# Ids of three groups loaded compactly and spread by TensorE, in a DLRM tower with pairwise interactions

**Profiler page.** The page is one execution under the profiler, slowest core; times in us unless marked ns, Lnnn a source line. Parts: engine busy times, 40 slices in busy tenths (PEclk is TensorE's granted clock), DMA queues, the critical chain, the costliest instruction groups (busy, mean ns, idle before and its releaser), DMA issues.

```text
span 122.5 us, 3394 instructions; the slowest of 8 cores (119.1 to 124.2 us)
## 1 busy us (share of the span) xinstructions
PE 107.2 (87%) x1488; PEld 59.1 (48%) x1488; DVE 83.4 (68%) x95; ACT 53.1 (43%) x59; POOL 38.0 (31%) x36
## 2 busy tenths in 40 slices
PE   6939969989780499999999999999999999999691
PEld 4514434545340225465555555544555565458570
DVE  1069992899900836935978878896999999842201
ACT  2169898779990009989999211000000000011110
POOL 0620898334421444641633442533330000000000
PEclk9995999999999555799999999999999999999999
DMA  3999999999999999810000000000000000000000
GB/s 50 269 201 292 346 229 338 362 187 303 225 173 209 160 323 388 294 39 16 5 11 11 5 11 5 11 5 16 5 5 5 0 0 5 3 5 0 0 0 0
DMA packets 5846, 13.83 MB, mean 113 GB/s; under 512 B 1480, under 2 KB 2632, under 8 KB 5576
## 3 DMA queue, kind: packets, MB, share of 16 engines
q1 hardware_dynamic: 4368, 12.55, 37.6%
q0 software_dynamic: 1024, 0.53, 2.7%
q10 hardware_dynamic: 440, 0.55, 1.9%
HBM read 13.62 MB, written 0.00 MB: 111 GB/s over the span
## 4 chain that ended last, share of the span: by engine, by line
PE 76%; ACT 8%; issue 8%; DMA 5%; DVE 2%; SPq 0%; DVEq 0%; ACTq 0%
PE t_ps L430 27%; PE h_ps L479 21%; PE picked_ps L419 15%; DMA wide<-in_pick_ids 5%; ACT hot L285 5%; PE t_ps L434 5%; PE t_ps L553 3%; ACT hot L288 2%; PE t_ps L516 2%; PE t_ps L419 2%; DVE hid L403 1%; PE t_ps L531 1%; DVE ln_rstd L399 0%; DVE hid L405 0%; PE t_ps L524 0%
## 5 line engine op out<-in xcount | busy, mean ns | idle before, releaser
L361 DVE TENSOR_TENSOR u<-t_ps,x_cols 128x1024 f32<-128x1024 f32 x50 | 58.0, 1212 | 11.4 <-PE t_ps L430 5.8
L235 POOL DMA_INDIRECT x_rows<-in_table,index x32 | 37.8, 1183 | 52.0 <-DMA x_rows<-in_table,index 25.9
L430 PE MATMUL t_ps<-x_cols,w_sb 32*128 32x256 f32 x360 | 35.6, 419 | 6.1 <-issue 5.2
L430 PEld LDWEIGHTS t_ps<-x_cols,w_sb 32*128 32x128 f32 x360 | 21.8, 191 | 20.3 <-issue 15.7
L285 ACT ACTIVATE hot<-wide,early_sb 128x1024 f32<-128x1024 int32 x22 | 25.0, 1138 | 14.2 <-DMA wide<-in_pick_ids 13.0
L419 PE MATMUL picked_ps<-hot,tables_sb 128*32 128x256 f32 x368 | 25.2, 402 | 3.2 <-DVE hot L342 2.2
L479 PE MATMUL h_ps<-u,dw 128*16 128x256 f32 x400 | 27.9, 394 | 0.0
L342 DVE TENSOR_SCALAR hot<-wide,early_sb 128x1024 f32<-128x1024 int32 x32 | 21.9, 753 | 6.6 <-DMA wide<-in_pick_ids 6.6
L288 ACT ACTIVATE hot<-hot 128x1024 f32<-128x1024 f32 x22 | 23.3, 1059 | 0.7
L419 PEld LDWEIGHTS picked_ps<-hot,tables_sb 128*32 128x32 f32 x368 | 13.0, 115 | 14.4 <-issue 6.7
L479 PEld LDWEIGHTS h_ps<-u,dw 128*16 128x16 f32 x400 | 9.9, 98 | 14.9 <-issue 6.9
(11 more groups left out here) (35 smaller groups left out, 19.5 us busy)
## 6 DMA issues: line engine op xcount, KB each, us to landing
wide<-in_pick_ids SPq DMA_DIRECT2D x6, 512.0 KB, 7.4
tables_sb<-in_pick_tables SPq DMA_DIRECT2D x6, 320.0 KB, 27.6
dw<-in_dense_w SPq DMA_DIRECT2D x4, 304.0 KB
w_sb<-in_w_pairs SPq DMA_DIRECT2D x1, 1216.0 KB
tables_sb<-in_pick_tables SPq DMA_DIRECT2D x4, 256.0 KB, 10.9
w_sb<-in_w_pairs SPq DMA_DIRECT2D x1, 960.0 KB
w_sb<-in_w_pairs SPq DMA_DIRECT2D x1, 704.0 KB
consts_sb<-in_consts SPq DMA_DIRECT2D x1, 562.0 KB
```

What stands on the lines that cost most here:

```text
L235: pool.indirect_dma_start(x_rows[:, j, n, :], None, table, bass.IndirectOffsetOnAxis(ap=index[:, j, n:n + 1], axis=0),).then_inc(gathered[ ...
L361: nc.vector.tensor_tensor(u[:, n % U_RING], t_ps[:, bank:bank + 2], x.to_broadcast([128, 2, 2, PER_CORE]), ALU.mult).then_inc(u_ok, 1)
L430: return nc.tensor.matmul(t_ps[:, bank, k, :], w_sb[rows, at:at + ROW], x_cols[rows, a, :], start=True, stop=True)
```

**Old kernel.**

| what | value |
|---|---|
| time, median of 3 runs | 127.65 us (127.33 to 128.59) |
| the profiled execution's own time | 126.63 us |
| span on the page | 122.5 us (cores 119.1 to 124.2) |
| PE, DVE, ACT, POOL busy | 107.2, 83.4, 53.1, 38.0 us |
| moved by DMA | 13.83 MB |

**Computes.**

```python
e = stack([tbl_f[ids[:, f]] for f in range(40)], axis=1)     # 2048 x 40 x 32, float32
idx_i, idx_j = all 780 pairs of fields
t = einsum('bpe,pef->bpf', e[:, idx_i], W)                   # W: 780 x 32 x 32
p = einsum('bpf,bpf->bp', t, e[:, idx_j])
h = p @ dense_w + dense_b                                    # 780 -> 16
z = layernorm(h, eps=1e-3) * gamma + beta
h = concatenate([z, dense_ctx], axis=1)                      # 32 wide
h = maximum(h @ W_top1 + b_top1, 0)                          # 512
h = maximum(h @ W_top2 + b_top2, 0)                          # 256
y = h @ W_top3
```

**Patch.** The ids of picked groups 0, 1 and 2 come in one load of 128 KB: a tensor of 128 x 256 that holds each of the twelve fields' ids in one partition, and zeros elsewhere. VectorE converts it to float, and TensorE copies a row to all 128 partitions by a matmul of one row group (32 partitions), whose weights are 1 in that row; ScalarE and VectorE move the result from PSUM to `wide`. The six picked groups stand at places 0, 1, 2, 4, 6, 8 instead of 0, 1, 2, 3, 5, 7. In the load queue the ids and table of group 3 come ahead of most of W, and those of groups 4 and 5 ahead of W's later parts. VectorE now makes 30 blocks instead of 32, ScalarE 24 instead of 22, in another order, and five start-up matmuls become two.

```diff
 QUARTER = PER_CORE // QUARTERS
-KINDS = "PPPPGPGPGG"
+KINDS = "PPPGPGPGPG"
 PICK_S = [s for s in range(GROUPS) if KINDS[s] == "P"]
...
 BLOCKS = [(g, v) for g in range(PG) for v in range(PICK_V[g])]
-MAKERS = ("VVAVVVAV", "VVAVAVVV", "VVAVVAVV",
-          "AVVVVVVAAV", "VVVAVAVVAV", "AAAAAAAAAA")
+MAKERS = ("VVVAVAVV", "AVVVVVVA", "VVVVVAAV",
+          "VVVVVAAVAA", "VVAVVVVAAA", "AAAAAAAAAA")
 TURNS = PER_CORE // 32
...
 FIRST = [min(n for n, p in enumerate(PAIRS) if s in p[1:]) // 2 for s in range(GROUPS)]
-PICKED_BY = [16, 27, 34, 37, 37, 44, 46, 49, 49, 51, 51, 54, 54, 54, 54, 54, 54, 54, 54, 54, 54, 54, 54, 54, 54]
-VECTOR_AT = [0, 0, 0, 0, 0, 0, 0, 0, 0, 0, 0, 0, 0, 0, 0, 0, 0, 0, 0, 1, 1, 1, 1, 1, 1, 2, 2, 2, 4, 4, 4, 4]
+PICKED_BY = [16, 28, 32, 33, 39, 42, 42, 44, 44, 45, 45, 51, 51, 51, 52, 54, 54, 54, 54, 54, 54, 54, 54, 54, 54]
+VECTOR_AT = [0, 0, 0, 0, 0, 0, 0, 0, 0, 0, 0, 0, 0, 0, 0, 0, 0, 0, 0, 0, 0, 0, 0, 0, 3, 3, 3, 3, 3, 3]
 DIAG = ((((0, 0), (0, 1), (0, 2), (1, 3)), ((3, 0), (2, 1), (2, 2), (2, 3))),
...
 T_BANKS = 6
+SPREAD = 3
+SPREAD_AT = (0, 4, 10)
 U_RING = 8
...
 LAST_SLOT_LATER = [(0, 0), (0, 1), (0, 2), (1, 0), (1, 1), (0, 3), (1, 2), (1, 3)]
-WARM_START = 5
+WARM_START = 2
 KEEP_WARM = (1, 5)
...
     return sum(m % AHEAD == k % AHEAD for m in range(i + 1))
+def spread_bank(g, r):
+    return 2 * (g % 2) + r // 2
+def spread_row(g, r):
+    return 2 * (g // 2) + r % 2
 def half_at(n):
...
     return sum(maker(*b) == maker(g, v) for b in BLOCKS[:block_no(g, v) + 1])
-def tower(nc, ids, pick_ids, pick_tables, early, dense_ctx, table, w_pairs, dense_w, consts, w2, out):
+def tower(nc, ids, first_ids, pick_ids, pick_tables, early, dense_ctx, table, w_pairs, dense_w, consts, w2, out):
     ctx = ExitStack()
...
         index = sb("index", [128, GG, TURNS], I32)
-        early_sb = sb("early_sb", [128, GG + 4 * V_MAX])
+        early_sb = sb("early_sb", [128, GG + 4 * V_MAX + SLOTS])
+        ids_raw = sb("ids_raw", [128, PER_CORE], I32)
+        ids_row = sb("ids_row", [128, PER_CORE])
         x_rows = sb("x_rows", [128, GG, TURNS, EMB])
...
         base = early_sb[:, 0:GG]
+        def only_row(g, r):
+            rows = slice(32 * spread_bank(g, r), 32 * spread_bank(g, r) + 32)
+            at = GG + 4 * V_MAX + spread_row(g, r)
+            return early_sb[rows, at:at + 1].to_broadcast([32, 128]), ids_row[rows, :]
         def row_of(g, v, sign):
...
             return t_ps[:, M1 + m, 0, :]
-        index_in, early_in = sem("index_in"), sem("early_in")
+        def spread_ps(g, half):
+            bank = 2 * (g % 2) + half
+            return t_ps[:, bank, :, :].rearrange("p k n -> p (k n)")
+        index_in, early_in, ids_in = sem("index_in"), sem("early_in"), sem("ids_in")
+        ids_ok, spread_mm, spread_act, spread_dve = sem("ids_ok"), sem("spread_mm"), sem("spread_act"), sem("spread_dve")
         gathered = [sem(f"gathered{k}") for k in range(AHEAD)]
...
             return (pick_ok, PICK_S.index(s) + 1) if KINDS[s] == "P" else (cols_ok, GATHER_S.index(s) + 1)
+        def wait_wide(engine, g):
+            if g < SPREAD:
+                engine.wait_ge(spread_act, act_spreads(g))
+                engine.wait_ge(spread_dve, min(g + 1, 2))
+            else:
+                engine.wait_ge(wide_in[g], 16)
+        def act_spreads(g):
+            return sum(1 if n < 2 else 2 for n in range(g + 1))
         def load_wide(queue, g):
...
             sp.dma_start(index[:, :, :], ids).then_inc(index_in, 16)
-            load_wide(sp, 0)
-            load_wide(sp, 1)
+            sp.dma_start(ids_raw[:, :], first_ids).then_inc(ids_in, 16)
             load_table(sp, 1)
-            load_wide(sp, 2)
             load_table(sp, 2)
             load_w(0)
+            for g in range(SPREAD, WIDE_RING):
+                load_wide(sp, g)
+                load_table(sp, g)
+            load_w(1)
             load_dw(slice(0, DW_EARLY), dw_in)
-            load_w(1)
-            load_wide(sp, 3)
-            load_table(sp, 3)
-            load_w(2)
-            for g in (4, 5):
+            for g in range(WIDE_RING, PG):
                 sp.wait_ge(hot_used, PICK_AT[g - WIDE_RING + 1])
...
                 load_table(sp, g)
-                if g == 4:
-                    load_w(3)
-                    load_dw(slice(DW_EARLY, None), dw_late_in)
+                if g == WIDE_RING:
+                    load_w(2)
+            load_dw(slice(DW_EARLY, None), dw_late_in)
+            load_w(3)
             sp.dma_start(known[:, :], dense_ctx).then_inc(dense_in, 16)
...
                 n = block_no(g, v)
-                act.wait_ge(wide_in[g], 16)
+                wait_wide(act, g)
                 if n >= HOT_RING:
...
             act.wait_ge(early_in, 16)
-            copied = 0
+            def spread_out(g):
+                for half in range(1 if g < 2 else 2):
+                    act.wait_ge(spread_mm, 2 * g + half + 1)
+                    nc.scalar.activation(wide[:, g, 2 * half * PER_CORE:2 * (half + 1) * PER_CORE], spread_ps(g, half), ACT.Copy)\
+                      .then_inc(spread_act, 1)
+            copied = spread = 0
             for g, v in BLOCKS:
...
                     continue
+                while spread < SPREAD and block_no(g, v) >= SPREAD_AT[spread]:
+                    spread_out(spread)
+                    spread += 1
                 while copied < PG and block_no(g, v) >= PICK_AT[copied + 1] + 4:
...
                 n = block_no(g, v)
-                dve.wait_ge(wide_in[g], 16)
+                wait_wide(dve, g)
                 if n >= HOT_RING:
...
             nc.vector.memset(h_ps[:, 0, :], 0.0).then_inc(zeroed, 1)
+            dve.wait_ge(ids_in, 16)
+            nc.vector.tensor_copy(ids_row[:, :], ids_raw[:, :]).then_inc(ids_ok, 1)
             dve.wait_ge(early_in, 16)
...
                   .then_inc(index_ok, 1)
+            def spread_out(g):
+                dve.wait_ge(spread_mm, 2 * g + 2)
+                nc.vector.tensor_copy(wide[:, g, 2 * PER_CORE:], spread_ps(g, 1)).then_inc(spread_dve, 1)
+            spread = 0
             for d in range(DUOS):
                 for at, b in zip(VECTOR_AT, [b for b in BLOCKS if maker(*b) == "V"]):
+                    while at == d and spread < 2 and block_no(*b) >= SPREAD_AT[spread]:
+                        spread_out(spread)
+                        spread += 1
                     if at == d:
...
                 nc.tensor.matmul(t_ps[:, 0, 0, :], hid1[:, 0, 0:128], hid1[:, 0, :], start=True, stop=True)
+            def spread_ids(g):
+                for r in range(SLOTS):
+                    weights, rows = only_row(g, r)
+                    part = nc.tensor.matmul(t_ps[:, spread_bank(g, r), r % 2, :], weights, rows, start=True, stop=True)
+                    if r % 2:
+                        part.then_inc(spread_mm, 1)
+            pe.wait_ge(ids_ok, 1)
+            pe.wait_ge(early_in, 16)
+            spread_ids(0)
+            spread_ids(1)
             pe.wait_ge(zeroed, 1)
...
                 for g, v in BLOCKS[PICKED_BY[d - 1] if d else 0:PICKED_BY[d]]:
+                    if v == 4 and g + 2 < SPREAD:
+                        pe.wait_ge(spread_act, act_spreads(g))
+                        pe.wait_ge(spread_dve, g + 1)
+                        spread_ids(g + 2)
                     pick(g, v)
+                if d == 0:
+                    pe.wait_ge(spread_act, act_spreads(SPREAD - 1))
+                    pe.wait_ge(spread_dve, 2)
                 if d == 1:
...
         "pick_tables": pick_tables,
-        "early": np.concatenate([base, rows[0], -rows[0], rows[1], -rows[1]], axis=1),
+        "early": np.concatenate([base, rows[0], -rows[0], rows[1], -rows[1],
+                                 np.tile(np.eye(32, SLOTS, dtype=np.float32), (4, 1))], axis=1),
         "table": all_rows,
...
         dense = dense.reshape(2 * DENSE, QUARTERS, QUARTER).transpose(1, 0, 2).reshape(128, QUARTER)
+        first = np.zeros((128, PER_CORE), np.int32)
+        for g in range(SPREAD):
+            for r, f in enumerate(PICKED[g]):
+                first[32 * spread_bank(g, r) + spread_row(g, r)] = ids[:, f]
         in_maps.append({f"in_{k}": v for k, v in {
-            "ids": np.ascontiguousarray(rows_of), "pick_ids": np.ascontiguousarray(picked),
+            "ids": np.ascontiguousarray(rows_of), "first_ids": first, "pick_ids": np.ascontiguousarray(picked),
             "dense_ctx": np.ascontiguousarray(dense), **shared}.items()})
...
     out = nc.dram_tensor("out", (QUARTERS, QUARTER), F32, kind="ExternalOutput").ap()
-    tower(nc, aps["ids"], aps["pick_ids"], aps["pick_tables"], aps["early"], aps["dense_ctx"], aps["table"], aps["w_pairs"],
+    tower(nc, aps["ids"], aps["first_ids"], aps["pick_ids"], aps["pick_tables"], aps["early"], aps["dense_ctx"], aps["table"], aps["w_pairs"],
           aps["dense_w"], aps["consts"], aps["w2"], out)
```

**Estimate beforehand.** Bound early by waits for one-hot blocks behind id loads, late by VectorE's multiplications (2.35 us a duo). Seventh duo at 47 instead of 60.15 us saves 13, less small late stalls: net about 11, so 116.5 us, range 112 to 122.

**Effect.** The kernel now needs 4.6% more time.

The changed kernel took 133.57 us (median of 4 runs, 132.67 to 137.39) against 127.49 us before: 4.6% slower, ratio 1.0464 with a 95% interval of 1.031 to 1.062. The profiled execution took 132.81 us, and its cores span 119.8 to 130.6 us, where before they spanned 119.1 to 124.2: the slowest cores got slower and the fastest did not get faster. Ratios leave out executions in which one die ran disturbed, and where a pair of kernels has too few others, single times are given.

The account below looks back on a forecast made before the run.

Parts of the forecast that it names:

- The first multiplication starts near 26 us: Start of the kernel: 24 VectorE blocks and two evacuations precede the first multiplication, near 26 us, about where it was.
- 16 for 24 blocks: Before the first multiplication: VectorE makes 24 blocks at 0.67 us each, 16 us.
- 1.2 for two moves out of PSUM: Before the first multiplication: two evacuations by VectorE, about 1.2 us.
- The first block at about 7.8 us instead of 9.35: Start-up: 128 KB load, copy, TensorE spreads at low clock and two evacuations give the first block at about 7.8 us.
- The low clock that I had put it at: Start-up: TensorE's spreads of the ids, before the first block, were taken to run at the low clock.
- Three duos, six blocks, three more duos, a transpose and some friction: After the first multiplication: 7, 4 and 7 us plus transpose and friction, no id waits; seventh duo at 47 us.
- Behind the seventh duo: Late part: ScalarE's blocks cost perhaps 1 us, the third gathered load a new stall of 1 to 2 us.
- The feared wait for the third group: Duo 12: its gathered load is paced by duo 9's product, transpose at duo 10; 1 to 2 us of new stall.
- ScalarE's two more blocks: ScalarE's 24 blocks, 2.2 us each, end near 65 us, costing perhaps 1 us; in the rival they delay duos 9 to 16.
- The rival: VectorE's first transpose awaits eight gathers, ScalarE delays duos 9 to 16, low clock returns: 129 us; slower by over 1%, 0.06.

**Why the prediction was wrong.**

The forecast was 116.5 us, 9% faster, with 112 to 122 as the range; the kernel took 133.57 us, 4.6% slower than before.

- **The main cause of the outcome.** The change put VectorE's wait for the new 128 KB id load ahead of the two small index additions that release GpSimd's gathers, and it put the first gathered group at place 3 of the order (it was place 4), where its transpose stands ahead of VectorE's first multiplication. The first gather started at 6.04 to 8.00 us instead of 3.34 to 3.85. With the additions put ahead of the wait, and nothing else, the kernel took 125.9 us, 1.1% faster than before, where the changed kernel on the same chip was 5.5% slower (135.57 us). Neither half does it alone: the new order with the old loads took 125.86 and 127.53 us, the new loads with the old order 122.99 and 123.52, beside 124.70 to 125.61 before.
- **"The first multiplication starts near 26 us", the step that failed.** It counted VectorE's own work and put the wait for the eight gathers of place 3 at nothing. Measured 29.84 to 42.73 us; 42.73 on the slowest core, 16.7 us late, most of the 17 us between forecast and result. With eight gathers in flight instead of three the first multiplication started at 25.99 to 26.60 us on four cores, so VectorE's own work does end near 26. Part of that is luck: the terms (7.8 for the first block, 16 for 24 blocks, 1.2 for two moves out of PSUM) add up to 25.0, and the rounding up to 26 made good for a first block that came late.
- **What the 16.7 us are made of.** Three gathers at a time may be in flight, so eight take three turns. Even with the gathers started early and none held, the rows were there at about 29 to 30 us on most cores (the new order with the old loads). The late start adds some 2.5 us on the slowest core (6.04 us against about 3.6), and more where it meets slow landings: when the changed kernel was measured again, a core without any held instruction began to multiply at 38.34 us. The largest part on the slowest core is one gather instruction that lasted 10.50 us instead of about 1.
- **What held that instruction.** VectorE's unbroken run of comparisons, 14.00 us for 21 blocks. On some cores one gather instruction that begins inside it is held until about its end: 10.50 us on the slowest core (15.61 to 26.11, the run ends at 25.30), 8.78, 3.30 and 2.75 us on three others. Ten of 13 such instructions in all profiles ended 0.8 us after the run. Short memsets after every third block, which lengthen VectorE's work by some 2 us, left none over 2 us on any core, and the ratio to before was 1.022 instead of 1.046 (1.055 in the second measurement). The Trainium skill, "SBUF — State Buffer", section "SBUF: two separate sides", says that the descriptors of a DMA issued from GpSimd are written by GpSimd itself, and that a VectorE instruction in a 2-port mode locks GpSimd out of the port pair that they share for as long as it lasts. The traces agree that VectorE is what holds it, though no row names the mode of the comparisons, and here one gather was held across some 14 of them, not one, while on core 6, in the same kernel and under the same kind of run, three gathers took 1.02 or 1.03 us each. Which core is hit isn't settled. Where the first gather started at 5.6 us or later, in three turns beside whole runs (the changed kernel twice, and the new loads with the old order), 10 of 24 cores had such an instruction; where it started before 4 us (the kernel before, the new order with the old loads, and the additions put first), 3 of 24. So the late start seems to make a hit likelier; why is not shown. Since eight cores are timed by their slowest, one hit sets the time.
- **"The first block at about 7.8 us instead of 9.35".** Blocks began at 8.70 to 10.66 us, on average 1.0 us later than before (7.13 to 9.86), not earlier. The 9.35 that I took was one of the two latest cores. On the slowest core the new load landed 4.2 us after its issue, and the spread took 3.3 us more. The low clock that I had put it at was not there: while TensorE copied the ids, from 6 to 10 us, its granted clock was 1.00 on all cores.
- **Three duos, six blocks, three more duos, a transpose and some friction, 21 us in all (from 26 to 47).** A duo is two multiplications of VectorE. Measured 23.5 us on the slowest core. The largest wait there was 3.61 us for TensorE at the third duo, where 32 of its matmuls took 3.57 us at a granted clock of 0.50; behind, at 1.00, 24 of the same took 1.29. TensorE had stood idle for want of the gathered rows. On core 0, at full clock, the stretch took 24.9 us, with 3.8 us of waiting for the second gathered group (place 5); in the kernel with the additions first that wait was 7.2 us on core 1. I had allowed no wait for gathers there.
- **Behind the seventh duo** the forecast allowed 2 to 3 us more than before for ScalarE's blocks and for the third gathered group. Measured 64.4 us to the end on the slowest core, 64.05 before. The feared wait for the third group (place 7) was there, 2.15 us, but little of it is left in the sum, and ScalarE's two more blocks appear nowhere in the chain of waits.
- **The rival.** The other side was told with the right mechanism, "VectorE stands at its first transpose while eight gathers land", and with the low clock's return, at 129 us and a chance of 0.06. The rows were at hand. On core 6 before, the eighth gather started at 21.88 us, and the eleventh, which waits for its landing, at 29.06: the rows were there at 28.8 us, later than the 26 at which the transpose would be wanted, without any late start. And core 3 before shows both delays at once, a gather instruction of 7.39 us and VectorE waiting 6.59 us at its first transpose. The forecast was read from core 6 alone, and this sum wasn't made.

Core 6 of the kernel before, with GpSimd's waits for gathers in total (us, times, longest), then core 3:

```profile
21.88 0.94 POOL L235 DMA_INDIRECT x_rows<-in_table,index  x1 [1.03 <-DMA x_rows<-in_table,index]
...
29.06 1.32 POOL L235 DMA_INDIRECT x_rows<-in_table,index  x1 [0.70 <-DMA x_rows<-in_table,index]
```

```profile
POOL x_rows L235 <- DMA x_rows<-in_table,index: 28.7, 12, 5.3
```

```profile
12.57 7.39 POOL L235 DMA_INDIRECT x_rows<-in_table,index  x1 [5.58 <-DMA x_rows<-in_table,index]
```

```profile
40.01 0.45 DVE L375 STREAM_TRANSPOSE x_cols<-x_rows 128x256 f32<-128x256 f32 x1 [6.59 <-issue]
```

**What to carry to other kernels.**

When an order is changed, go through every supply of the new first consumer, those too that were never seen waiting: their start, the turns they come in, and their landing while the queues are full. Look at all cores, since one of eight can already show the wait that the others do not. A wait put into an engine's program holds back everything behind it, so a new load's wait belongs behind the small instructions that release another engine. And long unbroken runs of VectorE's comparisons beside gathers issued by GpSimd were here a lottery that eight cores draw at once: keep the gathers ahead of the run or break it.

**What the runs showed of the hardware.**

- A gather instruction that takes 0.94 to 1.1 us when nothing is in its way took up to 10.50 us beside an unbroken run of VectorE's comparisons. One over 2 us was found on two of eight cores before and on four of eight in the changed kernel (both times it was profiled), and on none with a 0.27 us memset after every third comparison. It was found on none either in two kernels whose runs were whole, the new order with the old loads and the changed kernel with eight gathers in flight, so one profile without it proves little by itself; that ten of 13 ended 0.8 us after the run, whatever its length, is the stronger sign.
- A gather landed 6.8 to 9.8 us after its issue in the first 40 us of core 6 before (median 8.1), while the DMA share was near 1.0, and 8.7 to 11.5 us on core 3 of the new order with the old loads; late in the changed kernel, with the queues empty, it landed in 2.6 us (issued at 97.05 us, landed at 99.67).
- TensorE's granted clock fell to 0.50, the lower of its two levels, after it had run no matmul from 30 us on for want of rows; it stayed there while matmuls ran again, from 43 to 50 us, and was 0.94 in the 5 us behind. In each row stand the busy time of TensorE, its weight loads, VectorE, ScalarE and GpSimd, the granted clock, the DMA share and GB/s:

```profile
30.00:35.00 5.00, 0.00 (x0) 0.00 (x0) 0.00 (x0) 4.94 (x6) 0.83 (x1) 0.85 1.02 209
35.00:40.00 5.00, 0.00 (x0) 0.00 (x0) 0.00 (x0) 1.63 (x2) 1.99 (x3) 0.50 1.01 332
40.00:45.00 5.00, 1.03 (x10) 0.89 (x11) 2.64 (x3) 0.00 (x0) 2.83 (x3) 0.50 0.97 326
45.00:50.00 5.00, 5.00 (x44) 2.16 (x42) 2.40 (x3) 0.00 (x0) 2.41 (x3) 0.50 0.12 20
```

- With eight gathers in flight the four cores of one die spanned 120.3 to 125.1 us and those of the other 111.5 to 116.9, in six runs out of six. In the one that was profiled the slow four lost some 8 us between 16 and 24 us. No row names the cause.
